# A criss-cross attention layer on 8 cores: row sums and residual preloaded into PSUM by ScalarE, and the splits of the column stage dealt out anew

**Profile.** The page is one execution under the profiler, slowest core; times in us unless marked ns, Lnnn a source line. Parts: engine busy times, 40 slices in busy tenths (PEclk is TensorE's granted clock), DMA queues, the critical chain, the costliest instruction groups (busy, mean ns, idle before and its releaser), DMA issues.

```text
span 566.1 us, 12004 instructions; the slowest of 8 cores (563.3 to 566.1 us)
## 1 busy us (share of the span) xinstructions
PE 412.7 (73%) x3976; PEld 243.2 (43%) x3976; DVE 438.8 (78%) x553; ACT 327.7 (58%) x624; POOL 307.4 (54%) x245
## 2 busy tenths in 40 slices
PE   0000000299999997977677689999999999999997
PEld 0000000263454545576666545545555555455553
DVE  1787877925566674979889988888888888888884
ACT  0000000023579996947667568777787778777873
POOL 0000000015255544069899788787877788777775
PEclk9999999979999997999999999999999999999999
DMA  8999999459999509006777567777777877777762
GB/s 248 335 342 343 344 343 316 124 151 304 340 331 287 173 1 278 21 2 190 225 223 225 184 186 213 202 210 221 218 211 191 227 217 220 205 203 213 226 199 78
DMA packets 33516, 124.12 MB, mean 219 GB/s; under 512 B 3760, under 2 KB 4528, under 8 KB 27184
## 3 DMA queue, kind: packets, MB, share of 16 engines
q1 hardware_dynamic: 31824, 121.65, 70.6%
q10 hardware_dynamic: 1632, 1.70, 1.1%
HBM read 106.56 MB, written 16.78 MB: 218 GB/s over the span
## 4 chain that ended last, share of the span: by engine, by line
PE 49%; DMA 15%; DVE 14%; issue 9%; ACT 5%; SPq 5%; POOL 2%; DVEq 0%; ACTq 0%; POOLq 0%
PE banks L658 14%; PE banks L507 10%; DVE parts L947 7%; PE banks L662 7%; DMA tail<-x_chan_dram 6%; DMA region<-x_chan_dram 6%; SPq L347 5%; PE banks L622 5%; PE banks L521 4%; DMA feed<-x_rows_dram 4%; PE banks L624 3%; PE banks L623 3%; ACT tail L753 2%; DVE region L836 2%; PE banks L485 1%
## 5 line engine op out<-in xcount | busy, mean ns | idle before, releaser
L947 DVE SCALAR_TENSOR_TENSOR parts<-feed,scal,parts 128x1024 f16<-128x1024 f32 x82 | 126.1, 1542 | 4.4 <-POOL parts L441 3.8
L447 POOL TENSOR_TENSOR work<-wide,work 128x512 f16<-128x512 f32 x64 | 91.1, 1424 | 55.1 <-ACT work L818 51.9
L622 PE MATMUL banks<-work,parts 128*128 128x64 f16 (+1 forms) x680 | 80.5, 199 | 29.3 <-DVE parts L947 13.6
L658 PE MATMUL banks<-wv_high,work 128*128 128x512 f16 x256 | 97.1, 379 | 0.2 <-ACT work L818 0.2
L658 PE MATMUL banks<-wv_low,work 128*128 128x512 f16 x256 | 97.0, 379 | 0.0
L485 PE MATMUL banks<-mean_f 128*128 128x128 f32 x82 | 16.3, 369 | 107.3 <-DVE region L836 107.3
L622 PEld LDWEIGHTS banks<-work,parts 128*128 128x128 f16 x680 | 61.8, 97 | 60.7 <-issue 60.4
L433 POOL TENSOR_TENSOR resb<-resb,bias_out 128x512 f32<-128x512 f32 x64 | 82.3, 1285 | 0.0
L624 PE MATMUL banks<-work,parts 128*128 128x64 f16 (+1 forms) x680 | 80.6, 199 | 0.0
L623 PE MATMUL banks<-work,parts 128*128 128x64 f16 (+1 forms) x680 | 80.5, 199 | 0.0
L1054 DVE SCALAR_TENSOR_TENSOR wide<-banks,region 128x512 f32<-128x512 f32 x64 | 67.2, 1050 | 16.2 <-PE banks L624 14.6
(11 more groups left out here) (139 smaller groups left out, 871.4 us busy)
## 6 DMA issues: line engine op xcount, KB each, us to landing
feed<-x_cols_dram SPq DMA_DIRECT2D x64, 512.0 KB, 4.1
region<-x_chan_dram SPq DMA_DIRECT2D x29, 1024.0 KB, 26.6
tail<-x_chan_dram SPq DMA_DIRECT2D x20, 1024.0 KB, 16.4
out_dram<-resb SPq DMA_DIRECT2D x64, 256.0 KB, 4.3
feed<-x_rows_dram SPq DMA_DIRECT2D x28, 512.0 KB, 4.9
region<-x_chan_dram SPq DMA_DIRECT2D x12, 256.0 KB, 17.9
region<-x_rows_dram SPq DMA_DIRECT2D x4, 512.0 KB, 6.5
resb<-wv_dram ACTq DMA_DIRECT2D x1, 1024.0 KB, 6.6
```

The source lines that it names most:

```text
L447: nc.gpsimd.tensor_tensor(y_low[n % 2], y_sum[n % 2], y_high[n % 2], ALU.subtract).then_inc(y_ready, 1)
L622: pe.matmul(dst, x_high(f)[:, t, chunk], p_high[b % 2][:, cut], start=True, stop=False)
L658: pe.matmul(out_bank[n % 2], y_high[n % 2][:, k * P:(k + 1) * P], right[:, k], start=(k == 0 and right is wv_high), stop=False)
L947: nc.vector.scalar_tensor_tensor(out=low_parts_of, in0=x, scalar=alpha, in1=high, op0=ALU.mult, op1=ALU.subtract).then_inc(x_ready, 1)
```

**Starting point.**

- time, 3 runs: median 584.75 us (567.87 to 585.21)
- the profiled execution: 567.64 us, span of its slowest core 566.1 us
- busy, share of the span: PE (TensorE) 73%, DVE 78%, ACT 58%, POOL (GpSimd) 54%
- chain that ended last: PE 49%, DMA 15%, DVE 14%, issue 9%, ACT 5%
- L658, the first matmul of a projection (column stage): from 324.9 us on
- L433 POOL, bias on the residual, x64: 1285 ns each
- L790 ACT, residual copy, x124 (two a pair): 622 ns each
- L782 ACT, high part of x, x62: 1135 ns each
- L818 ACT, high part of the sum, x64: 631 ns each
- L1035 DVE, result, x64: 688 ns each
- 340 to 540 us: PE, DVE, ACT, POOL busy in each 40 us: 37.6 to 38.9, 34.5 to 34.8, 31.2 to 32.1, 29.6 to 33.2 us

**Task.**

```python
# x is (4, 512, 128, 128); the group norm has 32 groups; Wq, Wk are (64, 512), Wv is (512, 512)
def criss_cross(q, k, v):
    e_row = einsum('bchw,bchi->bihw', q, k)
    e_col = einsum('bchw,bcjw->bjhw', q, k)
    e_col = where(diag, -inf, e_col)
    attn = softmax(concatenate([e_row, e_col], axis=1), axis=1)
    a_row, a_col = attn[:, :w], attn[:, w:]
    return einsum('bihw,bchi->bchw', a_row, v) + einsum('bjhw,bcjw->bchw', a_col, v)

def reference(x, Wq, bq, Wk, bk, Wv, bv):
    n = group_norm(x)
    q, k, v = (einsum('bchw,oc->bohw', n, W) + b for W, b in ((Wq, bq), (Wk, bk), (Wv, bv)))
    return x + criss_cross(q, k, v)
```

**Change tried.**

- ScalarE copies the row sums of pair n into the PSUM bank (`seed_sums`) before TensorE weighs pair n, and TensorE adds to what is there. VectorE's addition of the row sums is gone. Two matmuls at the start of the row stage open the banks that nothing has written yet.
- ScalarE copies the residual, scaled, into the bank of the result (`seed_out`) before TensorE projects, instead of into `resb`. GpSimd's addition of the bias is gone; VectorE's last operation takes the bias itself.
- The high part of a column pair's x is made by GpSimd for all 64 pairs; ScalarE made 62 of them. The high part of the sum is still ScalarE's, now read from PSUM; the low part moves from GpSimd to VectorE, read from PSUM.
- Banks for the sums and for the results go from two to three each, and x has three places instead of two.
- `keep_rows` stores the row sums without scaling them.

Left out below are the names of semaphores and of the constant that goes away.

```diff
@@ -162,8 +160,8 @@
         score_bank = [banks[:, 2 + b] for b in range(SCORE_BANKS)]
         row_bank = [banks[:, b] for b in range(ROW_SUM_BANKS)]
         assert ROW_SUM_BANKS % 2 == 0
-        y_bank = [banks[:, b] for b in range(2)]
-        out_bank = [banks[:, 2 + b] for b in range(2)]
+        y_bank = [banks[:, b] for b in (6, 7, 0)]
+        out_bank = [banks[:, b] for b in (1, 2, 3)]
         turn_bank = [banks[:, 4 + b] for b in range(2)]
         bias_qk_bank, stat_bank, join_bank = banks[:, 5], banks[:, 7], banks[:, 7]
         warm_bank, bias_bank, z_bank = banks[:, 0], banks[:, 1], banks[:, 5]
...
@@ -295,14 +292,14 @@
         def pool_makes_both(f):
-            return f < READY or f < ROW_PAIRS and f % 3 == 0 or f in (ROW_PAIRS, ROW_PAIRS + 1)
+            return f < READY or f < ROW_PAIRS and f % 3 == 0 or f >= ROW_PAIRS
         def act_highs(f):
             return sum(not pool_makes_both(f2) for f2 in range(f + 1))
         def place_of(f):
-            return places[(f - ROW_PAIRS) % (3 if f < ROW_PAIRS else 2)]
+            return places[(f - ROW_PAIRS) % 3]
         def x_high(f):
             return place_of(f)[:, 0]
...
@@ -315,10 +312,8 @@
             if f < ROW_PAIRS:
                 if f >= 3:
                     eng.wait_ge(y_done, 2 * (f - 3) + t + 1)
-            elif f < ROW_PAIRS + 2:
-                eng.wait_ge(y_done, 2 * (f - 2))
             else:
-                eng.wait_ge(y_done, sums_before(f - 1))
+                eng.wait_ge(y_done, sums_before(f - 2))
         def probs(b):
...
@@ -370,10 +365,7 @@
                 if f < TILES:
                     sp.wait_ge(x_ready, f - FEEDS + 1)
-                    if n < FIRST_COPIES:
-                        sp.wait_ge(res_first, n + 1)
-                    else:
-                        sp.wait_ge(res_copied, n + 1 - FIRST_COPIES)
+                    sp.wait_ge(out_seeded, n + 1)
                     tile_load(f)
                 done = n - BEHIND
                 if done >= 0:
...
@@ -424,15 +416,6 @@
                 nc.gpsimd.tensor_tensor(probs(b), probs(b), factor.unsqueeze(2).broadcast_to([P, QUAD, P]),
                                         ALU.mult).then_inc(p_scaled, 1)
-            def bias(n):
-
-                if n < FIRST_COPIES:
-                    pool.wait_ge(res_first, n + 1)
-                else:
-                    pool.wait_ge(res_copied, n + 1 - FIRST_COPIES)
-                nc.gpsimd.tensor_tensor(resb[:, n % RESB], resb[:, n % RESB], bias_out[:], ALU.add
-                                        ).then_inc(res_biased, 1)
-
             def high(f):
                 wait_tile(pool, f)
...
@@ -440,11 +423,6 @@
                 rows = slice(0 if pool_makes_both(f) else 1, 2)
                 nc.gpsimd.tensor_scalar(x_high(f)[:, rows], tile_at(f)[:, rows], alpha, 1.0, ALU.mult, ALU.mult
                                         ).then_inc(x_high_pool, 1)
-
-            def low_sums(n):
-
-                pool.wait_ge(y_high_ready, n + 1)
-                nc.gpsimd.tensor_tensor(y_low[n % 2], y_sum[n % 2], y_high[n % 2], ALU.subtract).then_inc(y_ready, 1)
             pool.wait_ge(low_set, UNITS)
             pool.wait_ge(score_done, OWN_ITEMS)
...
@@ -470,10 +448,9 @@
                 high(f)
             for b in range((ROW_PAIRS - READY + 1) // 2 + LEAD, ROW_BANKS + LEAD):
                 scale(b)
-            pool.wait_ge(bias_out_ready, 1)
             for n in range(PAIRS):
-                low_sums(n)
-                bias(n)
+                if n + 2 < PAIRS:
+                    high(ROW_PAIRS + n + 2)
                 if n % QUAD == 0 and ROW_BANKS + n // QUAD + LEAD < BATCHES:
                     scale(ROW_BANKS + n // QUAD + LEAD)
...
@@ -616,12 +593,20 @@
                     last = pe.transpose(turn_bank[b % 2][:, r * P:(r + 1) * P], probs(b)[:, r, :], ident_f[:])
                 last.then_inc(p_turned, 1)
-            def weigh(dst, f, t, k, b, cut):
+            def weigh(dst, f, t, k, b, cut, start):
                 chunk = slice(k * P, (k + 1) * P)
-                pe.matmul(dst, x_high(f)[:, t, chunk], p_high[b % 2][:, cut], start=True, stop=False)
-                pe.matmul(dst, x_high(f)[:, t, chunk], p_low[b % 2][:, cut], start=False, stop=False)
-                return pe.matmul(dst, x_low(f)[:, t, chunk], p_high[b % 2][:, cut], start=False, stop=True)
+                pe.matmul(dst, x_high(f)[:, t, chunk], p_high[b % 2][:, cut], start=start, stop=False,
+                          skip_group_check=True)
+                pe.matmul(dst, x_high(f)[:, t, chunk], p_low[b % 2][:, cut], start=False, stop=False,
+                          skip_group_check=True)
+                return pe.matmul(dst, x_low(f)[:, t, chunk], p_high[b % 2][:, cut], start=False, stop=True,
+                                 skip_group_check=True)
+
+            def open_bank(bank):
+
+                return pe.matmul(bank, ident_b[:], far_b[:].unsqueeze(1).broadcast_to([P, QUAD, P]), start=True,
+                                 stop=True)
             def weigh_row(h):
                 b, r = divmod(h, QUAD)
...
@@ -631,7 +616,7 @@
                     pe.wait_ge(y_kept, (h - ROW_SUM_BANKS) // 2 + 1)
                 for k in range(KC):
                     last = weigh(row_bank[h % ROW_SUM_BANKS][:, k * P:(k + 1) * P], h // 2, h % 2, k, b,
-                                 slice(r * P, (r + 1) * P))
+                                 slice(r * P, (r + 1) * P), k == 0)
                 last.then_inc(y_done, 1)
             def weigh_columns(n):
...
@@ -639,34 +624,33 @@
                 f = ROW_PAIRS + n
                 pe.wait_ge(p_ready, b + 1)
                 pe.wait_ge(x_ready, f + 1)
-                if n < 2:
-                    pe.wait_ge(y_kept, (OWN - ROW_SUM_BANKS + n) // 2 + 1)
-                else:
-                    pe.wait_ge(y_summed, n - 1)
+                pe.wait_ge(y_seeded, n + 1)
                 for k in range(KC):
                     for w2 in range(2):
-                        last = weigh(y_bank[n % 2][:, k * P + w2 * CQ:k * P + (w2 + 1) * CQ], f, w2, k, b,
-                                     slice(r * P + w2 * CQ, r * P + (w2 + 1) * CQ))
+                        last = weigh(y_bank[n % 3][:, k * P + w2 * CQ:k * P + (w2 + 1) * CQ], f, w2, k, b,
+                                     slice(r * P + w2 * CQ, r * P + (w2 + 1) * CQ), False)
                 last.then_inc(y_done, 1)
             def project_values(n):
                 pe.wait_ge(y_high_ready, n + 1)
-                if n >= 2:
-                    pe.wait_ge(out_ready, n - 1)
+                pe.wait_ge(out_seeded, n + 1)
                 for k in range(KC):
                     for right in (wv_high, wv_low):
-                        pe.matmul(out_bank[n % 2], y_high[n % 2][:, k * P:(k + 1) * P], right[:, k],
-                                  start=(k == 0 and right is wv_high), stop=False)
+                        pe.matmul(out_bank[n % 3], y_high[n % 2][:, k * P:(k + 1) * P], right[:, k], start=False,
+                                  stop=False, skip_group_check=True)
                 pe.wait_ge(y_ready, n + 1)
                 for k in range(KC):
-                    last = pe.matmul(out_bank[n % 2], y_low[n % 2][:, k * P:(k + 1) * P], wv_high[:, k], start=False,
-                                     stop=(k == KC - 1))
+                    last = pe.matmul(out_bank[n % 3], y_low[n % 2][:, k * P:(k + 1) * P], wv_high[:, k], start=False,
+                                     stop=(k == KC - 1), skip_group_check=True)
                 last.then_inc(wv_done, 1)
             pe.wait_ge(bias_out_ready, 1)
             turn_probs(0)
             turn_probs(1)
+            pe.wait_ge(join_dve, 10)
+            for bank in y_bank[:2]:
+                open_bank(bank).then_inc(y_opened, 1)
             for h in range(OWN):
                 weigh_row(h)
                 if h % QUAD == QUAD - 1 and h + 1 < OWN:
...
@@ -775,21 +759,34 @@
                 nc.scalar.activation(x_high(f)[:, 0], tile_at(f)[:, 0], ACT.Copy, scale=alpha
                                      ).then_inc(x_high_act, 1)
-            def high_columns(n):
+            def seed_sums(n):
+
+                if n < 2:
+                    act.wait_ge(y_opened, n + 1)
+                    act.wait_ge(y_kept, ROW_PAIRS)
+                if n >= 3:
+                    act.wait_ge(y_ready, n - 2)
+                along_row = y_row.rearrange("p h (a n) -> p a n h", n=PAIRS)[:, :, n, :]
+                nc.scalar.activation(y_bank[n % 3].rearrange("p (a h) -> p a h", h=OWN), along_row, ACT.Copy
+                                     ).then_inc(y_seeded, 1)
+
+            def seed_out(n):
+
                 f = ROW_PAIRS + n
                 wait_tile(act, f)
-                wait_parts_free(act, f)
-                nc.scalar.activation(x_high(f), tile_at(f), ACT.Copy, scale=alpha).then_inc(x_high_act, 1)
-
-            def residual(n):
-
```

(83 more changed lines are left out.)

**Estimate beforehand.** TensorE nearly sets the column stage's pace at 3.39 us a pair, losing 0.34 us to VectorE's hand-over. Of the 64 x 0.34 = 22 us gap most is won: 567.6 - 20 = 548 us, range 540 to 561.

**Effect.** New time over old: 0.9639, so faster.

| | before | changed |
|---|---|---|
| time, 4 runs each | median 576.83 us (567.87 to 585.21) | median 547.98 us (547.22 to 566.18) |
| ratio to before | | 0.9639, interval 0.9608 to 0.967 |
| profiled execution, slowest core | 567.64 us, 566.1 us | 548.66 us, 546.9 us |
| column stage, all 8 cores | 242.1 to 242.9 us | 221.1 to 222.2 us |

The changed kernel is 3.6% faster.

What follows compares the result with a forecast made beforehand.

Steps and rivals of the forecast that it cites:

- the 1 to 2 us that were taken off for the start of the column stage: Start of the column stage: first columns must wait for all row sums and their seed, losing 1 to 2 us.
- TensorE's work: Column stage: projection 2.58, weighing 0.69 and transposes 0.12 us make 3.39 us a pair, to run almost unbroken.
- TensorE's gap: Column stage before: weighing starts 0.34 us late in each pair, 64 x 0.34 = 22 us, most of it to be won.
- VectorE's work: Column stage, changed kernel: falls to about 1.54 + 0.69 + 0.69 + 0.17 = 3.1 us a pair, under TensorE's 3.39.
- ScalarE's seed of the sums: Column stage, changed kernel: strided copy of some 0.6 to 0.9 us, bringing ScalarE to about 2.8 us.
- GpSimd's high part of x: Column stage, changed kernel: GpSimd falls from 2.7 us and the scalings to 1.6 us and the scalings.
- The loop: Column stage before: after the projection VectorE writes the result (0.69 us), row sums (1.05), then low part of x (1.54).
- the run-ahead: Column stage: a third bank and a third place let each engine run a pair ahead; no separate size given.
- The third place for x: Column stage: with a third bank it lets each engine run a pair ahead; no separate size given.
- The way to the other side: Column stage: GpSimd's high and VectorE's low part slow each other to about 2 us; 3.9 us a pair, 578 us; slower 0.08.

**Why the prediction was right, and where its steps were not.**

The forecast was 548 us with a range of 540 to 561; the median is 547.98 us, the ratio to before 0.9639. That the two meet to a tenth is luck: TensorE's pair came out 0.02 us longer than forecast, 1.3 us over 64 pairs, and the 1 to 2 us that were taken off for the start of the column stage were not lost.

**The cause.** Before, one pair of columns took some 3.7 us where TensorE's own work is 3.4 us, the transposes of every fourth pair included. VectorE made TensorE wait by the order of its work, though it was busy only 34.5 to 35.0 of 40 us; with the order alone put right, VectorE had too much to do. The order: VectorE added the row sums of pair n, which needs weighing n, and only then made the low part of x for pair n+1, which weighing n+1 needs. In the trace of before the addition starts at 442.81 us, when TensorE's weighing is done, the low part of x follows at 443.78, and the next weighing starts at 445.40:

```profile
442.81 1.05 DVE L1054 SCALAR_TENSOR_TENSOR wide<-banks,region 128x512 f32<-128x512 f32 x1 [0.26 <-PE banks L624]
443.78 1.28 DVE L947 SCALAR_TENSOR_TENSOR parts<-feed,scal,parts 128x1024 f16<-128x1024 f32 x1
```

Nearly all that TensorE waited for from 330 to 565 us of that trace is this low part of x; the waits that the profile shows (engine, line, waited for, us in total, times, longest) are less than the loss, as the ends of matmuls are modelled:

```profile
PE banks L622 <- DVE parts L947: 7.6, 15, 1.7
PE banks L662 <- POOL work L447: 0.9, 1, 0.9
```

With nothing but VectorE's low part of x and ScalarE's high part moved one pair ahead in the kernel before, the column stage fell from 242.4 to 233.7 us (medians over cores) and the time from 568.72 and 570.01 to 560.59 and 561.52 us. That is 9 of the 20.7 us of the stage. With the low part put back behind the sum in the changed kernel, the stage rose from 221.7 to 260.8 us, although no engine had more to do. These two runs show the order as a cause.

The other 12 us came with the rest of the change, and the busy times say by what. In the kernel with nothing but the two statements moved VectorE was busy 40.00 of 40 us, its low part of x at 1912 ns beside GpSimd's subtraction, which makes the low part of the sum. In the changed kernel the addition of the row sums on VectorE and the subtraction and the addition on GpSimd are gone (VectorE has taken over the low part of the sum, 0.68 us); VectorE is busy 31.2 to 33.0 of 40 us, the low part of x takes 1343 ns, and TensorE is busy 40.00 of 40. That the moved work brought the 12 us is read from these figures; no run moved it by itself, nor was it tried how they split between VectorE's relief and the shorter overlap with GpSimd. An estimate from the lengths alone speaks for the overlap: with the low part of x at 1.28 us, VectorE's work with the two statements moved would be 1.28 + 1.04 + 0.68 + 0.17 = 3.2 us a pair, under TensorE's 3.4.

**The terms of the sum.**
- TensorE's work was put at 3.39 us a pair; the changed kernel takes 3.29 us, and 3.76 us at every fourth, 3.41 on average, without a wait. This was the step that carried the forecast: TensorE would go unbroken.
- TensorE's gap was read from one pair, 0.34 us, and put at 64 x 0.34 = 22 us; 1 to 2 us were taken off for the first columns, which wait for all row sums and their seed. The stage gained 20.7 us, 0.32 a pair. From the last copy of the row sums to the first projection it is 0.9 us more than before (medians 5.4 and 4.5 us of 8 cores), but the first result comes no later (9.9 us after that copy in both).
- VectorE's work was put at 3.1 us a pair; it takes 1.34 + 0.68 + 0.69 + 0.17 = 2.9 us, as the low part of x, put at 1.54 us from a mean over more than the column stage, takes 1.34.
- ScalarE's seed of the sums was put at 0.6 to 0.9 us; it takes 1.07 us, so ScalarE has 0.60 + 1.07 + 1.18 + 0.15 = 3.0 us a pair and not 2.8. This cost nothing, as 3.0 is under 3.41, but of the other engines ScalarE is now the busiest, 33.8 to 34.4 of 40 us.
- GpSimd's high part of x was put at 1.6 us; it takes 1.33 to 1.43 us, and GpSimd waits for its tiles.

**Steps that missed.**
- The loop was told as result, row sums, low part of x. The result is not in it: the addition of the row sums at 442.81 waited for the weighing, and the result had run from 441.86 to 442.55, before that. In the loop the weighing (0.69 us) stands in its place. It cost the forecast nothing, as the gap was read from TensorE's starts and not added up from this loop.
- All of the gap was put down to VectorE's load and the run-ahead together. The order alone, with the amount of VectorE's work untouched, is worth 9 us.
- The third place for x was counted as a part of the gain. With two places in the changed kernel and all else kept the stage takes 221.6 to 222.6 us, as with three. The third banks are needed, though not for the reason given: without the third bank for the results (and with two places) the stage is 243.8 us, without the third for the sums 254.8 us (one core each). They are the price of seeding: ScalarE writes a bank two pairs ahead for the sums and one ahead for the results, so the bank is held longer, and with two banks ScalarE waits for VectorE at nearly every pair (66.5 us in all with two for the sums, 50.3 with two for the results).

**The way to the other side** that was named, VectorE and GpSimd slowing each other to 2 us, did not come: GpSimd's high part of x is there in time, with no idle time before VectorE's low part, which averages 1343 ns. Such slowing is real all the same: beside GpSimd's subtraction and addition the low part averaged 1912 ns in the kernel with only the two statements moved, which stayed at 561 us.

**What to carry to other kernels.**

When an engine is idle a little in every round, follow one round through the timeline and ask which operation in front of the late one waits for the idle engine itself; moving the late one ahead of that wait took two statements and was worth 9 us here. Then look at the busy time of the engine that fed it: at 40.00 of 40 us that engine was itself the limit here, and the rest of the gain came only with the work dealt out anew. Count two elementwise engines that overlap on SBUF at their overlapped lengths (1912 ns, not 1280). Work that another engine writes into an accumulator ahead of the matmuls holds the bank from that write on; count one more bank for it, or the writer joins the loop, as it did here with two banks (254.8 us instead of 221.7).

**What was not expected of the hardware.**

- ScalarE took 1071 ns to copy 128x512 f32 elements out of SBUF with a step of one row into PSUM, and 597 ns for the high part of the sum, as many elements read in order from PSUM and written to SBUF. VectorE's operation with the same stepped input took 1050 ns, against 688 ns for the result with its inputs in order.
- VectorE's low part of x took 1.28 us alone and 1.85 us beside a GpSimd operation on SBUF; GpSimd's subtraction took as little as 1.16 us by itself and 1.87 us beside it.
- TensorE adding to what ScalarE wrote into a bank cost no time that shows: the matmuls of the projection start 0.215 us apart before and after.
